# Unread products ahead of TensorE's waits at both ends of the run, in units of 128 columns, by another table

### What does this kernel compute?

```python
# x, ctx: (16, 128, 256)
x = _layernorm(x + _L0_attn_ref(x, ...))        # 16 heads of 16, causal
x = _layernorm(x + _L0_xattn_ref(x, ctx, ctx))  # the same, on the context, no projections
x = _layernorm(x + _L0_ffn_ref(x, ...))         # router over 16 experts; mixed q, k, v; attention; mixed output
x = _layernorm(x + _L1_attn_ref(x, ...))        # 16 query heads on 4 key/value heads, causal
x = _layernorm(x + _L1_xattn_ref(x, ctx, ...))  # linear attention with 64 relu features
x = _layernorm(x + _L1_ffn_ref(x, ...))         # gated FFN of 704, with 8 low-rank experts, top 2
```

### Which lines change?

The table `IDLE_PE` is another one, and its products have 128 columns instead of 256. In columns, it holds 111 units of 128 where the old one held 62. Ahead of the mixed q, k, v of sequence 0 (`M0 e.0`), 8 products of 256 columns become 22 of 128; between the end of sequence 0's M and the start of sequence 1's (`A1 pv0` to `M1 lg`) there were 2 units and there are 14; `B0 sc` gets 2; ahead of `F14 d.3` come 8 into a bank named in the entry, that of `B sc`. The products of `IDLE_BANK` are kept for sequence 0's A and left out of sequence 15's B. `TURNED = 1` names a constant that stood in the conditions before, with the same value.

```diff
 IDLE_PE = """
-A0 pj 1 | A0 xT 4 | M0 e.0 8 | M0 qkT 1 | M0 pT 1 | M0 o.0 3 | C0 fk 1 | A2 sc0 1 | F14 b.3 1 | B15 pj 1 | B15 xT4 1
-B15 fq 1 | B15 pj4 3 | F15 xT 4
+A0 sc0 2 | A0 pj 2 | A0 xT 9 | A0 sc1 3 | A0 oT 1 | M0 xT 1 | M0 lg 2 | M0 wT 1 | M0 e.0 22 | A1 pv0 1 | M0 qkT 5 | M0 s 1
+M0 pT 3 | M0 ao 1 | M0 o.0 5 | A1 oT 1 | C0 fk 4 | M1 xT 3 | M1 lg 1 | B0 sc 2 | A2 sc0 3 | F14 d.3 8 B sc | B15 pj 2
+B15 xT4 2 | B15 q4 1 | B15 fq 2 | B15 nd 4 | B15 pj4 8 | F15 xT 10 | F15 r 1
 """
+TURNED = 1
...
-                stage, step, n = entry.split()
-                idle_of[stage[0], int(stage[1:]), f"{stage[0]} {step}"] = int(n)
+                stage, step, n, *other = entry.split()
+                idle_of[stage[0], int(stage[1:]), f"{stage[0]} {step}"] = int(n), " ".join(other)
...
-                    n = idle_of.get((stage, turn, name), 0)
+                    n, other = idle_of.get((stage, turn, name), (0, ""))
                     if n:
-                        b = bank(name)
+                        b = bank(other or name)
...
-                            nc.tensor.matmul(b[:, 0:D], ident, wqkv0[:, 0, 0:D], start=True, stop=True)
+                            nc.tensor.matmul(b[:, 0:P], ident, wqkv0[:, 0, 0:P], start=True, stop=True)
...
-                        for n in IDLE_BANK[1 if g else 0]:
+                        for n in IDLE_BANK[1 if g else 0] if S is A and S.turn == 0 else ():
```

More of the change, by code:

```diff
@@ L674, in a_rep0 @@
                 def a_rep0():
-                    if A.turn == 0:
+                    if A.turn < TURNED:
                         probs_turned_alone(A, "A sc0", 0)
@@ L1262, in probs_turned @@
                 def probs_turned(S, k, half):
-                    alone = (S is A and S.turn == 0) or (S is B and S.turn == SEQS - 1)
+                    alone = (S is A and S.turn < TURNED) or (S is B and S.turn == SEQS - 1)
                     if not alone:
@@ L1273, in probs_turned @@
                         for g in (2 * half, 2 * half + 1):
-                            dve.wait_ge(alone_ps, G * (k if S is A else 2) + g + 1)
+                            dve.wait_ge(alone_ps, G * (2 * S.turn + k if S is A else 2 * TURNED) + g + 1)
                             v = nc.vector.tensor_copy(probsT[:, g, :], bank("A sc0" if S is A and k == 0 else "A sc1" if S is A else "B sc", g)[:, :])
```

### What did one profiled run look like?

One profiled execution on the slowest core, in us unless ns is written; L12 is line 12 of the kernel. 1 busy time (PEld: TensorE's weight loads), 2 busy tenths in 40 slices (PEclk: granted clock), 3 DMA queues, 4 the chain that ended last, 5 costly groups with the idle time before them and its releaser, 6 DMA issues.

```text
span 1255.0 us, 25914 instructions
## 1 busy us (share of the span) xinstructions
PE 1198.4 (95%) x9330; PEld 909.9 (73%) x9330; DVE 983.8 (78%) x2211; ACT 688.5 (55%) x2527; POOL 463.1 (37%) x613
## 2 busy tenths in 40 slices
PE   7898999999999999999999999999999999999987
PEld 6657686867768686877868687786868767586765
DVE  5646898887889889787889978788988878794444
ACT  3523465574746566484656658474655746354442
POOL 1132434353342435344333434434243533424312
PEclk9897999999999999999999999999999999999999
DMA  7651001011001001000100101110010101001000
GB/s 251 196 137 48 1 19 39 19 35 22 35 8 28 26 18 39 18 35 15 42 5 18 39 18 35 22 36 5 19 39 18 35 5 44 1 1 39 5 1 9
DMA packets 70975, 44.78 MB, mean 36 GB/s; under 512 B 48064, under 2 KB 60352, under 8 KB 70848
## 3 DMA queue, kind: packets, MB, share of 16 engines
q1 hardware_dynamic: 69856, 42.80, 11.8%
q10 hardware_dynamic: 992, 0.31, 0.1%
HBM read 40.87 MB, written 2.23 MB: 34 GB/s over the span
## 4 chain that ended last, share of the span: by engine, by line
PE 55%; DVE 31%; ACT 6%; issue 5%; POOL 2%; DMA 1%; SPq 0%; DVEq 0%; ACTq 0%; POOLq 0%
DVE probsT L1279 13%; PE ps L605 7%; PE ps L744 6%; PE ps L901 6%; PE ps L611 5%; PE ps L911 5%; DVE a_nmax L1259 4%; DVE a_probs L1253 4%; PE ps L926 4%; ACT a_probs L999 3%; PE ps L621 3%; PE ps L929 3%; PE ps L596 2%; PE ps L772 2%; PE ps L642 2%
## 5 line engine op out<-in xcount | busy, mean ns | idle before, releaser
L744 PE MATMUL ps<-wmoe,m_wx 128*128 128x384 f32 x1024 | 342.9, 488 | 3.0 <-issue 2.1
L744 PEld LDWEIGHTS ps<-wmoe,m_wx 128*128 128x128 f32 x1024 | 191.5, 190 | 127.9 <-issue 5.5
L1188 POOL TENSOR_TENSOR m_wx<-m_wbc,m_xT 128x512 f32<-128x512 f32 x128 | 162.0, 1270 | 184.5 <-PE ps L744 151.3
L999 ACT ACTIVATE a_probs<-a_probs,a_nmax 128x128 f32<-128x128 f32 x512 | 197.8, 388 | 58.8 <-DVE a_nmax L1259 57.4
L1279 DVE STREAM_TRANSPOSE probsT<-a_probs 32x512 f32<-32x512 f32 x300 | 210.3, 701 | 8.1 <-ACT a_probs L999 3.9
L1210 POOL TENSOR_TENSOR f_gu<-f_gu 128x384 f32<-128x384 f32 x96 | 93.4, 998 | 120.5 <-ACT f_gu L1093 120.4
L772 PE MATMUL ps<-wmo,m_wbc 128*128 128x256 f32 x512 | 117.1, 382 | 0.0
L1279 DVE STREAM_TRANSPOSE probsT<-b_probs 32x512 f32<-32x512 f32 x150 | 105.2, 701 | 2.1
L772 PEld LDWEIGHTS ps<-wmo,m_wbc 128*128 128x128 f32 x512 | 96.2, 190 | 14.4 <-POOL m_wbc L1195 0.2
L999 ACT ACTIVATE b_probs<-b_probs,b_nmax 128x128 f32<-128x128 f32 x256 | 98.8, 387 | 1.3 <-DVE b_nmax L1259 1.1
L1253 DVE TENSOR_TENSOR a_probs<-ps,mask 128x512 f32<-128x512 f32 x128 | 83.5, 674 | 17.4 <-PE ps L621 17.4
(11 more groups left out here) (261 smaller groups left out, 2274.9 us busy)
## 6 DMA issues: line engine op xcount, KB each, us to landing
m_wbc<-gate_weights SPq DMA_DIRECT2D x64, 256.0 KB, 3.7
wmoe<-in_moe_qkv SPq DMA_DIRECT2D x8, 768.0 KB, 9.7
a_xq<-in_x SPq DMA_DIRECT2D x64, 32.0 KB, 2.2
a_cq<-in_ctx SPq DMA_DIRECT2D x64, 32.0 KB, 2.2
a_xin<-in_x SPq DMA_DIRECT2D x16, 128.0 KB, 2.3
a_cx<-in_ctx SPq DMA_DIRECT2D x16, 128.0 KB, 2.3
wmo<-in_moe_o SPq DMA_DIRECT2D x1, 2048.0 KB, 21.1
out<-f_res SPq DMA_DIRECT2D x16, 128.0 KB, 1.7
```

What stands on the lines that cost most here:

```text
L744: mm = nc.tensor.matmul(b[:, 0:3 * H0], M.wx[:, n % RING, j * P:(j + 1) * P], wmoe[:, c, G * g + j, :], start=(n == 0 and j == 0), stop=(n ...
L999: a = nc.scalar.activation(p, p, ACT.Exp, bias=S.nmax[:, 4 * j + n:4 * j + n + 1], accum_out=S.rsum[:, h:h + 1])
L1188: nc.gpsimd.tensor_tensor(M.wx[:, n % RING, :].rearrange("p (j t) -> p j t", j=G), M.wbc[:, g, :].rearrange("p (j t) -> p j t", j=G), M.xT ...
```

### What were the times without the change?

| | |
|---|---|
| time, median of 3 runs | 1255.17 us |
| profiled execution, its own time / its span | 1256.77 us / 1255.0 us |
| TensorE (PE), busy | 1198.4 us, 95% |
| VectorE (DVE), busy | 983.8 us, 78% |
| ScalarE (ACT), busy | 688.5 us, 55% |
| GpSimd (POOL), busy | 463.1 us, 37% |
| the chain that ended last | PE 55%, DVE 31%, ACT 6%, issue 5% |
| mean granted TensorE clock | 0.987 |
| PE idle from 200 to 1000 us | 9.6 us of 800 |
| unread products of `IDLE_PE` (line 592) | 31 products of 256 columns, two records each |
| unread products of `IDLE_BANK` (line 631) | 15 of 256 and 9 of 384 columns, two records each |

### Faster or slower?

Change in run time: -0.79%.

The changed kernel takes 1246.48 us (median of 4 runs, 1245.16 to 1247.53) beside 1255.99 us of the kernel before (1254.55 to 1257.68): ratio 0.9921, 95% interval 0.9907 to 0.9935. The forecast was 1244 us in a range of 1239.5 to 1250.5. The profiled execution took 1247.36 us with a span of 1245.6 us, 9.4 us less than the span of before; its mean granted clock is 0.998 where it was 0.987.

What follows compares the result with a forecast made beforehand. The prediction took the chain of waits at both ends to run mostly through TensorE, partly lost to low clock or unread products; 6.5 us head plus 4.6 tail, about 11 us, gave 1244 us, range 1239.5 to 1250.5.

Steps and rivals of the forecast that it cites:

- 6.5 in the head: Head of the run: the prediction's total gain there from filling TensorE's gaps, counted as 6.5 us.
- That the new units ahead of 106 us keep the clock up: Head, 93 to 106.5 us: the new table fills most TensorE gaps, so the clock may hold from 106.5 to 120.5 us.
- That about 6 us of those 14 go: Head, 106.5 to 120.5 us: if the clock holds, about 6 of 14 us go, since steps follow each other on TensorE.
- That the low stretches near 33 and 90 us give another 1 to 2 us: Head, around 33 and 90 us: smaller low-clock stretches may give another 1 to 2 us.
- That leaving the products out of the last sequence's B is worth 4.6 us: Tail: without the unread products, the sums with the values start near 1206.6 us instead of 1211.26, 4.6 us earlier.
- may keep the clock up: Tail: eight new units fit the 2.28 us wait ahead of F14 d.3 and may hold the clock through it; no separate size.
- That time won at the ends carries to the end of the run: Middle: TensorE is nearly always busy there, so time won at either end should carry to the end of the run.
- That the clock falls all the same and the extra units delay ready steps, the way to 1257 us: Rival, head and tail: clock still falls and 49 further units delay ready steps, about 1257 us; chance of slower 0.04.

### Why was the prediction right?

The time fell by 9.5 us, from 1255.99 to 1246.48 us, for two reasons that do not need each other: TensorE's clock no longer falls to 1.2 GHz near 106 us (4.8 us in the traces), and in the last sequence's B the unread products that held up transposes with ready inputs are gone, while the clock stays up there (4.6 us together, of which 2.9 are the products and 1.7 the low clock). The forecast was 11 us, 6.5 in the head and 4.6 in the tail; its mechanism held, and the size of the head was too large: 5.4 us in the trace. The 6.5 were also less than the forecast's own two terms for the head, about 6 and 1 to 2, which add up to 7 or 8.

- **That the new units ahead of 106 us keep the clock up: right, and shown.** In the kernel before, TensorE ran 14 us from 106.5 us on at a granted clock of 0.51, and the 16 products of `C kv`, a step of sequence 0 in it, took 3.46 us; after the change the clock is 1.00 and they take 1.87. With only the stretch from 99 to 106 us filled as before and all else changed, `C kv` took 3.46 us again and the kernel 1250.75 us. With only that stretch filled as after and the rest of the head as before, `C kv` took 1.87 us and the kernel 1247.15 us, where with the whole head as before it took 1252.85. So nine units of 128 columns, where the old table had the columns of two, carry nearly all of the head's gain; a unit costs about 0.22 us (22 in a row take 4.91 us on the changed kernel's chain). In all three traces that have these waits as before the clock fell, in all five that have them filled it held. The waits were each 0.76 us or shorter; in the 13.5 us ahead of the fall TensorE was idle 2.6 us in all. The four that the units fill, in PE's timeline of the kernel before:

```profile
101.46 0.44 PE L596 MATMUL ps<-cst,a_qo 128*128 128x128 f32 x2 [0.51 <-ACT a_qo L992]
...
103.03 0.73 PE L791 MATMUL ps<-xf,c_cxT 32*128 32x128 f32 x16 [0.71 <-DVE a_x L1347]
...
105.11 0.44 PE L596 MATMUL ps<-cst,m_x 128*128 128x128 f32 x2 [0.76 <-DVE m_x L1249]
106.02 0.62 PE L611 MATMUL ps<-simn,m_xT 128*128 128x16 f32 x4 [0.47 <-ACT m_xT L992]
```

The Trainium skill ("TensorE: Matmul & The Clock Gate", section "A second HAM failure mode: psum-queue depth-cycling") tells of another kernel, with bf16 products of 512 columns, in which frequent very short idles between groups of products let the clock swing between its two levels. The trace agrees in so far as the clock fell here with no idle above 0.76 us in the 13.5 us ahead of it.

- **That about 6 us of those 14 go: the mis-sized term.** From `M1 lg` (the router's product of sequence 1) to `A2 sc0` (the first scores of sequence 2) it went from 15.99 to 11.20 us, 4.79 us. The forecast had the steps there follow each other on TensorE alone, and at the faster pace they do not. `A2 v` (the values of sequence 2) now waits 0.60 us for VectorE, so that from the step ahead of it, `A2 k`, to `A2 v` only 0.10 us went (1.86 to 1.76) though the products of `A2 k` shrank from 2.08 to 1.16 us; and from `C kv` to `M1 wT`, which now waits 0.2 us for VectorE's routing weights, 1.30 us went where the products of `C kv` shrank by 1.59. The row of `A2 v` in PE's timeline of the changed kernel:

```profile
114.64 1.10 PE L614 MATMUL ps<-wqkv,a_xT 128*128 128x256 f32 x4 [0.60 <-DVE b_probs L1256]
```

- **That the low stretches near 33 and 90 us give another 1 to 2 us: 0.6 of them arrive at `M1 lg` in this trace, and more in others.** The clock no longer falls there. But at 33 us the transposes then wait for ScalarE's probabilities, 0.24 us and more a group, and what was won (0.5 us at `M0 lg`, the router's product of sequence 0) was lost in this execution at the experts' first product, which came 0.3 us later than before: its broadcast weights landed 4.3 us behind their issue where they had taken 3.6 (medians of four). How much arrives differs from one execution to the next: in the five traces with the new units of the first 99 us the experts' first product starts between 58.95 and 60.23 us and `M1 lg` between 104.30 and 105.44, in the three with the old ones `M1 lg` starts between 106.02 and 106.38. At 90 us, in the changed kernel's trace, 1 us was won at the first mixed output, of which 0.6 was left behind it.

- **That leaving the products out of the last sequence's B is worth 4.6 us: right in size, and in its reason as far as the clock holds.** The forecast let the sums start about 2.2 us behind ScalarE's last probabilities; they start 2.26 us behind them. From `F14 d.3` (a late group of products of sequence 14's FFN) to the sums with the values it was 9.54 us and is 4.91. With the five products of 256 columns and the three pairs of a 384-column product and transposes put back alone, it was 7.85: 2.94 us is the price of the products at the full clock. The other 1.69 us are the clock, which the eight units in the wait of 2.3 us ahead of `F14 d.3` hold up. Without these units alone the stretch took 6.27 us, 1.36 more, since at 1.2 GHz the transposes and not ScalarE set the pace. So leaving the products out was worth 3.27 us by itself; the forecast had all 4.6 without the clock and said of the units only that they "may keep the clock up", and that its sum came out to 0.03 us is in this part luck. The kernel without the units took 1249.67 us, 3.1 us above the changed kernel; in its trace the part beyond the stretch stands in the middle of the run, ahead of the missing units.

- **That time won at the ends carries to the end of the run: right.** In both traces most turns of the middle last 71.98 us, and from `M2 lg` to `C15 fk` (the router's product of sequence 2 and the features of sequence 15) the changed kernel took 0.37 us more. With the head as before and the tail changed, the stretch from `F14 d.3` to the sums took 4.92 us, so that the tail's gain was there in full, and the head's was not; the kernel took 1252.85 us, 3.3 us less than the kernel before in the same series (1256.15).

- **That the clock falls all the same and the extra units delay ready steps, the way to 1257 us: did not come about.** The granted clock is 1.00 from 106.5 to 120.5 us and from 1194 to 1202. A delay shows at `B15 nd`, a step of the last sequence's B, 0.26 us: its 4 new units wait for their bank until 1210.91 us and end behind the inputs, and from the products ahead (`B15 fq`) to `B15 nd` 2.25 us pass instead of 1.99.

### What carries over to other kernels?

Here unread products paid where they ended before the awaited input came and the clock would have fallen without them; products ahead of inputs that were ready were plain cost, and more at the low clock (3.56 us instead of 2.32), so each must be checked against the releaser's time in the trace. Look for what lets the clock fall just ahead of the stretch that runs slowly: here four waits of 0.47 to 0.76 us were enough, and about two microseconds of filling in the right place gave back five. When a stretch is forecast to run at twice the pace, look for the other engine that will be waited for next; here it took one of six microseconds.

### What did the runs show of the hardware?

The fall of the clock is partly a matter of the execution. With the products of `IDLE_BANK` put back, the profiled execution fell to 1.2 GHz near 1162 us (granted clock 0.72 from 1162 to 1168), where nothing differs from the changed kernel. PE's timeline of that run, then of the changed kernel:

```profile
1162.04 1.03 PE L868 MATMUL ps<-b_probs,c_kdb 128*32 128x128 f32 x16 [1.28 <-ACT b_probs L1075]
...
1163.85 4.55 PE L775 MATMUL ps<-wmo,m_wbc 128*128 128x256 f32 x16
```

```profile
1163.86 0.65 PE L868 MATMUL ps<-b_probs,c_kdb 128*32 128x128 f32 x16 [1.28 <-ACT b_probs L1075]
...
1164.87 3.72 PE L775 MATMUL ps<-wmo,m_wbc 128*128 128x256 f32 x16
```

The same happened with the stretch from 99 to 106 us as before, and in both it cost 1.6 us (`C15 fk` to `B14 pj4`: 13.1 us against 11.45). The six other traces held the clock there. Such falls can be part of the spread of the runs of one kernel, and of why a difference of two medians exceeds what the changed stretch itself shows. The kernel before has a like spread: of its 31 runs beside the experiments four took 1252.6 to 1254.1 us at a mean granted clock of 0.994 or 0.995, the other 27 took 1254.4 to 1258.6 us at 0.987 to 0.992. Where the clock stayed up in those four is not known, as none of them left a trace; it may be the fall near 106 us that did not come. In the middle most turns repeat to 0.02 us, and now and then one is 0.1 to 0.9 us longer; the cause of that is open.
